# Attention with mixed heads: the division by the softmax sums moves from GpSimd to VectorE

**Profile.** How to read it: one execution, slowest core, us unless ns; L and a number is a source line. 1 busy time by engine, 2 the same in 40 slices (tenths; PEclk the granted TensorE clock), 3 DMA queues, 4 the chain that set the end, 5 groups by cost and what they waited for, 6 DMA issues and landing times.

```text
span 960.0 us, 17067 instructions
## 1 busy us (share of the span) xinstructions
PE 822.6 (86%) x6496; PEld 733.6 (76%) x6496; DVE 578.6 (60%) x1126; ACT 396.2 (41%) x701; POOL 384.1 (40%) x237
## 2 busy tenths in 40 slices
PE   3988799999959699999677989887799998689993
PEld 3878678888759599999555867767678877589993
DVE  3686464655512607777576865673674656347886
ACT  3354356666535406425112221322477665313330
POOL 2623323655324205241046585974412332134440
PEclk9998789999977789999798999998899999869998
DMA  6200543344112101210000000010545231021111
GB/s 221 54 0 7 136 120 81 87 118 122 43 64 88 44 1 45 88 45 1 15 24 1 1 1 0 1 61 1 136 102 137 73 81 53 1 66 50 49 33 35
DMA packets 33144, 54.81 MB, mean 57 GB/s; under 512 B 8764, under 2 KB 25948, under 8 KB 31952
## 3 DMA queue, kind: packets, MB, share of 16 engines
q1 hardware_dynamic: 32534, 51.20, 18.8%
q10 hardware_dynamic: 542, 2.68, 0.9%
HBM read 30.34 MB, written 0.82 MB: 32 GB/s over the span
## 4 chain that ended last, share of the span: by engine, by line
PE 63%; DVE 18%; issue 7%; ACT 5%; POOL 4%; DMA 1%; SPq 1%; DVEq 0%; POOLq 0%; ACTq 0%
PE PB L1463 36%; PE PB L1629 5%; PE PB L1904 4%; PE PB L1672 4%; PE PB L1656 3%; PE PB L1657 3%; PE PB L1885 2%; PE PB L1654 2%; DVE kg L1343 1%; DVE xn L983 1%; POOL vp L555 1%; PE PB L1638 1%; DVE xmx L1173 1%; PE PB L1801 1%; DVE slotH L1170 1%
## 5 line engine op out<-in xcount | busy, mean ns | idle before, releaser
L1629 PE MATMUL PB<-k,q1b 128*100 128x362 f32 x256 | 89.5, 367 | 11.4 <-ACT q1b L757 3.6
L1173 DVE TENSOR_REDUCE xmx<-PB 100x1 fp32r<-100x361 f32 x128 | 65.6, 530 | 44.0 <-PE PB L1629 43.2
L770 ACT ACTIVATE xp<-PB 128x800 f32<-128x800 f32 (+1 forms) x96 | 80.0, 833 | 25.4 <-PE PB L1657 23.6
L1275 DVE TENSOR_TENSOR hL<-h,hH 128x400 fp32r<-128x400 f32 x64 | 62.9, 995 | 24.0 <-ACT hH L869 24.0
L1656 PE MATMUL PB<-q1b,k 128*128 128x400 f32 (+1 forms) x192 | 68.8, 359 | 2.7 <-DVE xoL L1193 1.4
L555 POOL TENSOR_TENSOR vp<-a1v,rows 100x4096 f32<-100x4096 f32 x8 | 68.4, 8551 | 2.0 <-ACT a1v L898 2.0
L1657 PE MATMUL PB<-q2b,k 128*128 128x400 f32 (+1 forms) x192 | 66.6, 347 | 0.0
L865 ACT ACTIVATE h<-PB,cols 128x400 f32<-128x400 f32 x64 | 38.6, 602 | 64.2 <-PE PB L1463 56.6
L1463 PE MATMUL PB<-xH,slotH 128*128 128x256 f32 (+3 forms) x136 | 43.2, 318 | 25.0 <-DVE xL L1059 13.8
L1904 PE MATMUL PB<-a1pT,vp 100*128 100x100 f32 x512 | 59.0, 276 | 5.1 <-ACT a1pT L907 5.1
L1629 PEld LDWEIGHTS PB<-k,q1b 128*100 128x100 f32 x256 | 42.0, 169 | 27.3 <-issue 8.4
(11 more groups left out here) (291 smaller groups left out, 2554.9 us busy)
## 6 DMA issues: line engine op xcount, KB each, us to landing
k<-ksH SPq DMA_DIRECT2D x64, 181.0 KB, 3.2
f0raw<-we_dram SPq DMA_DIRECT2D x8, 1024.0 KB, 4.9
craw<-ctxT_dram SPq DMA_DIRECT2D x16, 384.0 KB, 3.7
k<-ksL SPq DMA_DIRECT2D x32, 181.0 KB, 3.2
f1raw<-wf_dram SPq DMA_DIRECT2D x12, 384.0 KB, 3.2
q<-qstH SPq DMA_DIRECT2D x32, 100.0 KB, 2.3
wraw<-wx_dram SPq DMA_DIRECT2D x5, 512.0 KB, 3.7
q<-qs SPq DMA_DIRECT2D x32, 50.0 KB, 2.6
```

The source lines that it names most:

```text
L770: nc.scalar.activation(xa["p"][0:CHUNK[c], c, 2 * gp:2 * gp + 2].rearrange("p g j q -> p g (j q)"), PB[0:CHUNK[c], bank:bank + 2, 0:2 * ST ...
L1173: ins = nc.vector.tensor_reduce(at, sc, AX.X, ALU.max)
L1275: nc.vector.tensor_tensor(f0["hL"][:, m // 8 % 2, m % 8], f0["h"][:, m % 4], f0["hH"][:, m // 8 % 2, m % 8].bitcast(F32), ALU.subtract).th ...
L1629: nc.tensor.matmul(PB[0:S, h % 2, 0:NK], xa["q1b"][s % 3][:, h % 4, h // 4], xa["k2"][s % 3][:, h // 4], start=True, stop=True).then_inc(s ...
```

**Timings so far.**

| | us |
|---|---|
| median of 3 runs | 964.03 (961.82 to 966.31) |
| the profiled execution | 961.81, span 960.0 |
| TensorE busy, whole span | 822.6 (86%) |
| VectorE busy | 578.6 (60%) |
| ScalarE busy | 396.2 (41%) |
| GpSimd busy | 384.1 (40%) |
| mixed values `vp`, line 555, GpSimd, 8 times | 68.4 |
| mixed keys `kg`, line 1343, VectorE, 8 times | 44.2 |

**Reference program.**

```python
def _L1_attn_ref(x, w_qkv, w_pre, w_post, w_out, b_out):   # 16 heads of 16
    qkv = x @ w_qkv
    q, k, v = jnp.split(qkv, 3, axis=-1)
    ...
    q = apply_rope(q)
    k = apply_rope(k)
    dots = jnp.einsum('bhid,bhjd->bhij', q, k) * scale
    dots = jnp.einsum('bhij,gh->bgij', dots, w_pre)
    attn = jax.nn.softmax(dots, axis=-1)
    attn = jnp.einsum('bhij,gh->bgij', attn, w_post)
    out = jnp.einsum('bhij,bhjd->bhid', attn, v)
    out = out.transpose(0, 2, 1, 3).reshape(B, T, E)
    return out @ w_out.T + b_out
```

**Patch.** The product of `z` and `rs` is taken out of GpSimd's program, at three places, and put into VectorE's, behind the reciprocals. The semaphores keep their counts.

```diff
-                    def probabilities(i, b):
-                        g.wait_ge(sem("a_rs"), A1 + 2 * i + b + 1)
-                        nc.gpsimd.tensor_tensor(a1["z"][:, b], a1["z"][:, b], a1["rs"][:, b].unsqueeze(2).broadcast_to([S, XH, S]),
-                                                ALU.mult).then_inc(sem("a_p"), 1)
-
                     def body(before, i, after):
                         mixed_values(i, 0)
-                        probabilities(i, 0)
...
-                            probabilities(i, 1)
                             if LAYERS > 4:
                                 split_weights("x1", [2])
                             return
...
                         rotated(after, 0)
                         mixed_values(i, 1)
-                        probabilities(i, 1)
...
                         nc.vector.reciprocal(a1["rs"][:, b], a1["sm"][:, b]).then_inc(sem("a_rs"), 1)
+                        dve.wait_ge(sem("a_rs"), A1 + 2 * i + b + 1)
+                        nc.vector.tensor_tensor(a1["z"][:, b], a1["z"][:, b], a1["rs"][:, b].unsqueeze(2).broadcast_to([S, XH, S]),
+                                                ALU.mult).then_inc(sem("a_p"), 1)
```

**Effect.** Change in run time: +1.8%.

The changed kernel took 981.83 us (median of 4 runs, 978.65 to 985.63) against 964.78 us for the kernel before: a ratio of 1.0185, 95% interval 1.0158 to 1.0213, some 17 us slower. Its profiled execution took 981.10 us, span 979.3. The forecast was 973.5 us, range 966 to 979.

What follows compares the result with a forecast made beforehand. The prediction took TensorE's repeated waits for chains through VectorE and GpSimd as the bound in the attention, so VectorE's queue counts. Losses of 5 + 1.5 + 3.7, about 10 us, gave 973.5 us, 80% range 966 to 979.

Steps and rivals of the forecast that it cites:

- Hardly any product was awaited on GpSimd: Attention: of GpSimd's eight products of 2.86 us hardly any was awaited, as TensorE needs a product only a half body later.
- A product costs 1.75 us on VectorE: VectorE gets eight products, estimated at 1.75 us each, from mixed keys of twice the width taking 3.48 us undisturbed.
- The product delays what stands behind it three times, 5 us: First two bodies and after the last reciprocals: product ahead of conversion and rotations puts 1.75 us on the path, about 5.
- VectorE and GpSimd exclude each other: On SBUF operands: mixed keys that met mixed values lasted 10.48 us, 7.0 more than undisturbed; a pair's second product meets this.
- The conversion behind the second product of a pair comes late mostly under TensorE's other work: Second product waits for mixed values; the conversion behind it comes 2.8 us later, mostly under TensorE's other work.
- The mixed values of the next pair come ahead of the mixed keys in the third and fourth bodies, 1.5 and 3.7 us: GpSimd starts mixed values about one microsecond earlier, VectorE's mixed keys wait: 1.5 us lost in third body, 3.7 in fourth.
- The sum of 5, 1.5 and 3.7 us: Whole attention: product delays (5), late mixed keys in third (1.5) and fourth body (3.7) add to about 10 us lost.
- The way to a faster kernel that the prediction named: Earlier mixed values pull the chain forward, VectorE's products fall into its waits: about 3 us gained, 961 us.

**Why the prediction was wrong.**

The prediction had the direction and most of the places in the attention where the time would be lost. Its sum was too small: about 10 us, where the change cost 17. It put TensorE's clock at nothing, and it missed one place where a product stands in the way and the price of the late conversions.

The main cause: the products went from GpSimd, where TensorE waited for none of them, into the queue of VectorE, whose chain TensorE does wait for; and they changed which engine comes first where VectorE and GpSimd exclude each other. With only the first product of a pair on VectorE the kernel took 972.75 us, with the first one put further back in VectorE's queue 975.77, and with GpSimd held until VectorE's mixed keys were done 966.56 (some 6 us of this gain lie in a collision that the kernel before had too), against 981.83 with the change and about 964 without.

- **Hardly any product was awaited on GpSimd.** Right: the trace before names nobody who waited for one.
- **A product costs 1.75 us on VectorE.** Right for three of eight (1.82 us). Five were held up by GpSimd: 2.78, 4.51, 4.51, 3.35 and 3.12 us. The prediction foresaw this behind the mixed values only; the 3.35 and 3.12 of the last body came from GpSimd's splits of the context and of weights.
- **The product delays what stands behind it three times, 5 us.** Right for these three: measured by the starts of TensorE's next pieces against the kernel before, it lost 1.92, 1.90 and 1.32 us at the first rotation, the second body's conversion and the last body's second one. With the first product moved behind the conversion and the queries' rotation, the loss of the first two bodies was gone (22.3 us in the second as before, 25.7 with the change). But the count was one short. In the last body the first product stood ahead of a conversion as well and took 3.35 us, and TensorE waited 4.99 us for that conversion, 0.83 before. With that product further back the wait was 1.56 us, though the mixed keys still took 8.95; with the second product back on GpSimd, so that the keys came first, it was 0.83, though the first product still stood there. It takes both, late keys and the product behind them.
- **VectorE and GpSimd exclude each other.** Right: mixed keys of 3.48 us alone took 10.49 beside mixed values of 7.47. The Trainium skill (SBUF — State Buffer, section "SBUF: two separate sides") says that the two engines share a pair of ports as an exclusive lock, which whoever starts first holds for its whole instruction; the trace agrees with these numbers.
- **The conversion behind the second product of a pair comes late mostly under TensorE's other work.** Wrong: put at nothing, it cost 2.0 us from the transposes ahead of the third body to the next ones and 0.6 in the same stretch one pair later. Only 0.3 and 0.5 of this are longer waits. These losses stayed at 2.0 and 0.6 us with GpSimd held until the mixed keys were done, and were gone with the second product back on GpSimd.
- **The mixed values of the next pair come ahead of the mixed keys in the third and fourth bodies, 1.5 and 3.7 us.** Right as to the order: the keys went from 3.95 and 4.03 to 8.57 and 8.95 us, and back to 3.97 and 4.03 with the second product on GpSimd. The price was another: in the third body the late keys cost TensorE nothing (21.6 us between the transposes around them before, with the change, and with GpSimd held), and in the fourth it lost 6.3 us. Of these 4.2 were a longer wait, most of which needed the first product's place too.
- **The sum of 5, 1.5 and 3.7 us.** This step failed: each term priced only a wait, and TensorE's work behind the waits was put at nothing. TensorE's waits grew by 10.0 us, the forecast's sum, but by luck: 5.1 for the 5, nothing for the 1.5, 4.2 for the 3.7, and 0.7 where the late conversions had been put at nothing. Its busy time in the attention grew by 7.0 us more (149.4 to 156.3) with the same matrix products, since the granted clock behind three of the longer pauses was 0.50 to 0.59 where the kernel before had 1.00. The scores of the third pair took 7.08 us instead of 5.61. Such a fall adds to a pause, in the second body 1.5 us to 1.9. The Trainium skill (Trainium Architecture — The Big Picture, section "What this means for kernel authors") says that TensorE runs at 1.2 or 2.4 GHz by its recent activity; the trace agrees: ahead of the stretch at 0.59 it had waited 2.35 us.

What stays open is how much of the 17 us a steady clock would have saved. With TensorE given needless work in its waits the changed kernel took 977.74 us and the kernel before 960.30, so the difference of 17 us stayed (their intervals are 2.8 and 1.7 us to either side): the kernel before gained too, as its clock had also fallen in two places. In the attention alone the difference shrank from 17.0 to 14.6 us, with two slow stretches left in the changed kernel. At one of these, the second body, an execution with a pause of 2.09 us and the clock at 1.00 took 23.9 us, and one with a pause of 2.11 and the clock at 0.57 took 25.5, so 1.6 us are the clock's there. The 7.0 us are read from the trace; that they would all come back is not shown.

The way to a faster kernel that the prediction named, mixed values that start earlier and pull the chain forward, worked against it: they started some 2 us earlier in the third and fourth bodies, counted from the transposes before them, and pushed the mixed keys behind them. TensorE did not wait longer for the keys themselves, but for what VectorE does after them.

**What to carry to other kernels.**

Before moving work to another engine, ask who waits for that engine's next piece, and put the moved work behind it: the place of four products decided 6 us here. An engine that is relieved starts its next long instruction earlier, and where two engines exclude each other that can push the urgent one behind the patient one; a wait that keeps the order gave back 15 us here, of which 6 lay in a collision that the kernel had before. In a chain that TensorE waits for, look at the granted clock behind each pause as well as at the pause.

**What the runs showed of the hardware.**

TensorE's granted clock fell behind pauses of 2.10 and 2.11 us in the changed kernel with needless work in some of its waits, to 0.73 at 640 to 644 and 0.57 at 553 to 557 us. Pauses alike in length did not always lead to this: with more of that work, a pause of 2.09 us at the same place as that of 2.11 left the clock at 1.00. In the changed kernel without it TensorE waited 1.74 us for the conversion ahead of the third pair's scores and 1.75 ahead of the fourth's, and the scores took 7.08 us the first time and 5.59 the second. A normalization with one tensor operand in SBUF is also held up by GpSimd: two such pieces took 8.18 us together beside mixed values of 7.48, and 0.74 elsewhere.
